# Four-layer mixture kernel on one core: set-up work moved between stages, the last attention output cut into pieces, and another order inside the attention layers

## The chip, the core and the metric

The kernel runs on one core of one Trainium2 chip as a single launch. The metric is the device time of that launch in microseconds (us). The matrix engine is TensorE (PE in the rows, PEld for its weight loads), the others are VectorE (DVE), ScalarE (ACT), GpSimd (POOL) and SyncE (SP), whose queue issues the DMAs.

## The reference, cut to what matters

The input x is 32 rows of 32 tokens of 128 numbers, so 1024 tokens. Four layers each add to it a feed-forward part of a conditioned copy of it:

```python
x = x + L0_ffn(L0_cond(x, ...))   # LoRA expert MLP, then experts mixed by a mean gate
x = x + L1_ffn(L1_cond(x, ...))   # per-row linear, then top-2 of 8 routed experts
x = x + L2_ffn(L2_cond(x, ...))   # gated experts, then a 6-layer local-attention transformer
x = x + L3_ffn(L3_cond(x, ...))   # masked softmax pooling, then top-2 of 8 routed experts

# L2_cond: 8 experts and a shared one
h_e = silu(x @ Wg[e]) * (x @ Wu[e]);  y += gate[e] * (h_e @ Wd[e])
# L2_ffn, six times (16 heads of 64, window 32):
q, k, v = split(shift_tokens(x) @ Wqkv)
q, k    = rotary(l2norm(q) * q_scale), rotary(l2norm(k) * k_scale)
x       = x + (softmax(causal(8 * q @ k.T)) @ v) @ Wo       # attention output
x       = x + (a * gelu(g)) @ W2,  a, g = split(layernorm(shift_tokens(x)) @ W1 + b1)
```

## The kernel before

Features lie on the 128 partitions and tokens along the free dimension, in two halves j = 0 and 1 of 512 tokens. Each engine has its own program, written in order by hand, and semaphores join them; there is no scheduler. An engine executes strictly in its written order, so an instruction that waits holds up all that stand behind it.

Large products are made of three rounded ones. A number is split into a high part (a rounded copy) and a low part (the number less its high part), and `product` computes high times high, low times high and high times low. Every weight and every operand so used has to be split first, by a cast and a subtraction of 128 partitions.

The stages that this change touches follow each other:

- **Routed stage** (layer 1's feed-forward, function `top2`). Sixteen units g (8 experts, 2 halves) run through up product, GELU, split, down product. VectorE's `weigh(n)` scales a unit's result and GpSimd's `add` adds it to x (`x_res`). VectorE also splits the next expert's weights (`routed_split`). Inside unit g = 8 it already splits the first expert of the next stage (`gated_split(0)`, 128x1536).
- **Gated stage** (layer 2's condition). Eighteen units g (9 experts, 2 halves), each four times a product for the gate and one for the up half, then a multiply on VectorE and a down product. Before its first unit VectorE splits x (`x_high`, `x_low`), scales x by the gates and rounds the copies (`gated_in(0)`, `gated_in(1)`), splits expert 1's weights (`gated_split(1)`) and rounds two blocks of the attention weights (`w_high`, `v` and `qk0`). GpSimd subtracts the low parts `xg_low`.
- **Attention stage**, six layers of 16 steps k; a step is a pair of heads of one half (8 steps to a half). In step k TensorE does `project(k)`, `scores(k-2)`, `weighted(k-5)` and `norms(k)`; in the first four steps of a half also two products for the values. The numbers behind k are in the table `LAGS`. The feed-forward of the half before is spread into these steps; the tables `PE_AT`, `ACT_AT` and `DVE_AT` give for each of its pieces a step of the half and a slot of that step, and the loops `layer` (TensorE) and `steps` (the others) say where a slot stands. `scores(k)` is followed by `front(k)` on VectorE, the exponential on ScalarE (`exponents`), `sums` on VectorE, `shares` on GpSimd, a transposition `turned` on VectorE, four DMAs that place the blocks, and `weighted(k)` on TensorE; ScalarE's `gather` copies its result out.
- **Ends of the attention stage.** Ahead of it VectorE clears the buffer `pbd` (tile name `w`), waits for the gated stage's result `v` (tile name `y`), clears the first token's column in `xs_high` and `xs_low`, and splits the shifted v (`split_shifted`), while GpSimd subtracts the low parts of the two blocks of attention weights (`split_weights`). After the last step of layer 5 TensorE drains: steps 16 to 20 hold only `weighted` and `scores`, and then the whole attention output of half 1 (`attention_out(l, 1, 0, 8)`, eight head pairs), the layer norm and the feed-forward of that half run one after the other.

Tile names in the rows: `region_h` holds hidden units, the heads' outputs and rotated keys; `scratch` and `region_a` are shared by many; `ps` is PSUM; `l2w` and `w_high`/`w_low` are the attention layers' weights.

Of the kernel before, what the change touches and what calls it, by code (L numbers as in the profile page):

```python
# [15 lines left out]
P = 128  # L16
# [7 lines left out]
E = 8  # L24
# [25 lines left out]
ACT_AT = dict(square=(5, 3), scale=(6, 0), gates=(6, 5), high=(7, 5), v=(12, 5), qk0=(13, 5), qk1=(2, 5))  # L50
DVE_AT = dict(attended=(5, 1), apply=(5, 4), ups=((7, 0), (7, 3), (7, 3)), out=(7, 4))
# [37 lines left out]
def program(nc, x_d, ids_d, types_d, const_d, small_d, w0_d, k16_d, k8_d, ew_d, l1_d, gw_d, l2_d, l3_d, out_d):  # L89
    with ExitStack() as ctx:  # L90
# [258 lines left out]
        def _(pe):  # L349
# [346 lines left out]

            def between(l, k, slot):
                if k >= STEPS:
                    return
# [49 lines left out]
            attention_out(l, 1, 0, HP)  # L749
# [43 lines left out]
        def _(act):  # L793
# [62 lines left out]
            top2(r1)  # L856

# [103 lines left out]
            def steps(l, first, end):  # L961
                for k in range(first, end):
                    feed_forward(l, k, 0)
                    if live(l, k, "exps"):
                        exponents(*of(l, k, "exps"))
                    feed_forward(l, k, 1)
                    if k < STEPS:
                        squares(l, k)
                    feed_forward(l, k, 2)
                    if live(l, k, "logs"):  # L970
                        norm_logs(*of(l, k, "logs"))
                    if live(l, k, "inverse"):
                        inverse_norms(*of(l, k, "inverse"))
                    if k < STEPS and k % HP < TH:
                        values(l, k // HP, 2 * (k % HP))
                    feed_forward(l, k, 3)
                    feed_forward(l, k, 4)
# [3 lines left out]
                    if k < STEPS and k % HP < TH:  # L981
                        values(l, k // HP, 2 * (k % HP) + 1)

            nc.scalar.preload_act_table_set("natural_log_exp_and_others")
# [34 lines left out]
        def _(dve):  # L1019
# [139 lines left out]
            def top2(r):  # L1159
# [43 lines left out]
                for g in range(FIRST_BY_DVE - 1, NH * E):  # L1203
# [13 lines left out]
            top2(r1)  # L1217

            def gated_in(e):
                if e >= 2:  # L1220
                    dve.wait_ge(S["c2_u"], (e - 1) * NH * FC)
                for j in range(NH):
                    if e == 0:
                        dve.wait_ge(R1["add"], (E - 1) * NH + j + 1)
                        nc.vector.tensor_copy(half(x_high, j), half(x_res, j)).then_inc(S["c2_xh"], 1)
                        dve.wait_ge(S["c2_xh"], j + 1)
                        tt(half(x_low, j), half(x_res, j), half(x_high, j), ALU.subtract).then_inc(S["c2_xl"], 1)
                    gate = gate_c[:, e * ROWS + j * HR:e * ROWS + (j + 1) * HR]
                    tt(by_row(half(xgs[:, e % 2, :], j)), by_row(half(x_res, j)), per_row(gate), ALU.mult)\
                        .then_inc(S["xg_whole"], 1)  # L1230
                    dve.wait_ge(S["xg_whole"], XG_MIXED + e * NH + j + 1)
                    nc.vector.tensor_copy(half(xg_high[:, e % 2, :], j), half(xgs[:, e % 2, :], j)).then_inc(S["xg_high"], 1)

            gated_in(0)
# [438 lines left out]
```

## Time and profile before

| what | us |
|---|---|
| median of the runs | 1325.66 (1320.65 to 1328.88, 3 runs) |
| the profiled execution's own time | 1325.82 |
| its span, first to last instruction | 1324.0 |
| TensorE busy in the span | 1216.8 |
| VectorE busy | 956.4 |
| GpSimd busy | 833.1 |
| ScalarE busy | 693.4 |

The profiled execution lies 0.16 us above the median, and 1.8 us of it lie outside its span. In the trace the routed stage of layer 1 ends at 280.4 us, the gated stage runs from 285.7 to 445.5, the attention stage from 449.7 to 1238, and the last layer follows. TensorE's busy time is an upper view of its work, since the ends of its pipelined products are modelled; where it is idle, it is idle.

### The profile page before, as it was taken

The numbers are of one execution on the slowest core, as the hardware profiler recorded it, in microseconds if no ns is written. First come the engines' busy times: TensorE is split into PE (matmuls) and PEld (weight loads), VectorE is DVE, ScalarE is ACT, GpSimd is POOL, SyncE is SP. The second block draws the span as 40 slices with busy tenths as digits, with TensorE's granted clock in tenths as the row PEclk, the third lists the DMA queues.
The fourth block names the chain that finished last, engine by engine and source line by source line (L and its number), as shares of the span: only waits on it lengthen the run. The fifth ranks groups of instructions, "written<-read, shape, count | busy, mean of one in ns | idle before, by whom it ended". The sixth has DMA issues, their size and how long they took to land.

```text
span 1324.0 us, 35980 instructions
## 1 busy us (share of the span) xinstructions
PE 1216.8 (92%) x14352; PEld 813.7 (61%) x14352; DVE 956.4 (72%) x1979; ACT 693.4 (52%) x1215; POOL 833.1 (63%) x690
## 2 busy tenths in 40 slices
PE   8899999969999789999989998999899989996687
PEld 4586668757888556565656565565556565653465
DVE  2584458876776688788778877887878787873476
ACT  1002058845555466556555665666565655651375
POOL 0243443237888799796868786878677877760043
PEclk9897999989999899999999999999999989997799
DMA  8001000030110012022211221122111211201000
GB/s 348 0 1 48 25 1 1 1 146 25 48 48 25 0 19 55 15 42 49 53 33 21 53 51 33 20 53 52 34 37 36 49 35 34 39 15 17 1 1 16
DMA packets 112711, 52.23 MB, mean 39 GB/s; under 512 B 105624, under 2 KB 106520, under 8 KB 111920
## 3 DMA queue, kind: packets, MB, share of 16 engines
q1 hardware_dynamic: 112560, 49.97, 14.6%
q8 instruction: 125, 2.05, 0.7%
q14 instruction: 26, 0.21, 0.1%
HBM read 36.83 MB, written 0.52 MB: 28 GB/s over the span
## 4 chain that ended last, share of the span: by engine, by line
PE 78%; DVE 7%; issue 5%; POOL 5%; ACT 3%; DMA 1%; SPq 0%; POOLq 0%; DVEq 0%
PE ps L351 77%; POOL x_res L1443 1%; ACT scratch L795 1%; DVE scratch L1021 1%; POOL ghid_low L1443 1%; POOL scratch L1443 1%; ACT region_h L795 1%; DVE y L1024 1%; POOL region_h L1443 1%; ACT xs_high L795 0%; DMA w<-in_w 0%; PE ps L459 0%; DVE srow L1021 0%; DVE ps L1021 0%; DVE smax L1304 0%
## 5 line engine op out<-in xcount | busy, mean ns | idle before, releaser
L795 ACT ACTIVATE scratch<-ps 128x512 f32<-128x512 f32 x310 | 181.7, 597 | 215.5 <-PE ps L351 192.5
L1443 POOL TENSOR_TENSOR ghid_low<-region_h,ghid_high 128x512 fp32r<-128x512 f32 x94 | 129.8, 1407 | 122.1 <-ACT ghid_high L795 120.8
L1443 POOL TENSOR_TENSOR swp_odd<-swp_odd,trig 128x512 f32<-128x512 f32 x96 | 123.0, 1281 | 53.7 <-DVE swp_odd L1285 53.7
L795 ACT ACTIVATE region_h<-ps 128x512 f32<-128x512 f32 x144 | 85.3, 594 | 119.8 <-PE ps L351 118.1
L1443 POOL TENSOR_TENSOR scratch<-scratch,trig 128x512 f32<-128x512 f32 x96 | 122.6, 1277 | 33.9 <-DVE scratch L1285 33.7
L1443 POOL TENSOR_TENSOR x_res<-x_res,scratch 128x512 f32<-128x512 f32 x48 | 64.8, 1353 | 120.8 <-DVE scratch L1024 88.7
L351 PEld LDWEIGHTS ps<-w,region_a 128*64 128x64 f32 x1536 | 86.3, 142 | 57.4 <-issue 56.3
L351 PE MATMUL ps<-w,region_a 128*64 128x128 f32 x1536 | 110.2, 288 | 9.4 <-DMA w<-probt 7.5
L351 PE MATMUL ps<-xs_high,w_high 128*128 128x512 f32 x192 | 88.1, 459 | 24.8 <-issue 15.1
L351 PE MATMUL ps<-scratch,const 128*32 128x64 f32 (+1 forms) x3096 | 93.9, 256 | 11.1 <-DVE scratch L1285 4.6
L1443 POOL TENSOR_TENSOR probn<-prob,srec 128x256 f32<-128x256 f32 x96 | 59.2, 616 | 68.5 <-DVE srec L1317 68.2
L795 ACT ACTIVATE ghid_high<-region_h 128x512 fp32r<-128x512 f32 x168 | 101.7, 628 | 0.0
L1443 POOL TENSOR_TENSOR xg_low<-scratch,xg_high 128x512 fp32r<-128x512 f32 x34 | 51.8, 1532 | 72.2 <-DVE xg_high L1105 68.1
L351 PEld LDWEIGHTS ps<-scratch,const 128*32 128x32 f32 (+1 forms) x3096 | 49.2, 107 | 74.1 <-issue 48.8
L351 PE MATMUL ps<-region_h,l2w 128*128 128x512 f32 x192 | 88.8, 607 | 0.8 <-ACT region_h L795 0.8
L351 PE MATMUL ps<-scratch,l2w 128*128 128x512 f32 x144 | 77.0, 635 | 10.3 <-ACT scratch L795 8.1
L1021 DVE TENSOR_TENSOR ghid_low<-region_h,ghid_high 128x512 fp32r<-128x512 f32 x82 | 56.2, 723 | 32.5 <-ACT ghid_high L795 32.5
L795 ACT ACTIVATE region_a<-ps 128x512 f32<-128x512 f32 x96 | 56.5, 589 | 43.2 <-PE ps L351 43.1
L351 PE MATMUL ps<-xs_high,w_low 128*128 128x512 f32 x192 | 77.9, 406 | 0.0
L351 PE MATMUL ps<-xs_low,w_high 128*128 128x512 f32 x192 | 77.5, 415 | 0.0
L1021 DVE TENSOR_TENSOR region_h<-ps,trig 128x512 f32<-128x512 f32 x96 | 65.2, 679 | 14.2 <-ACT scratch L795 14.0
L1285 DVE STREAM_SHUFFLE swp_odd<-ps 128x512 f32<-128x512 f32 x96 | 71.2, 741 | 0.0
(221 smaller groups left out, 3161.3 us busy)
## 6 DMA issues: line engine op xcount, KB each, us to landing
l2w<-in_l SPq DMA_DIRECT2D x24, 512.0 KB, 4.1
region_a<-in_gw SPq DMA_DIRECT2D x9, 768.0 KB, 4.3
w<-probt SPq DMA_DIRECT2D x192, 32.0 KB, 2.0
w<-probt_odd SPq DMA_DIRECT2D x192, 32.0 KB, 2.0
region_b<-in_l SPq DMA_DIRECT2D x1, 4612.0 KB, 25.3
region_a<-in_ew SPq DMA_DIRECT2D x2, 2048.0 KB, 12.6
l2w<-in_l SPq DMA_DIRECT2D x6, 384.0 KB, 3.7
region_b<-in_l SPq DMA_DIRECT2D x1, 2068.0 KB, 7.7
```

Source lines behind the costliest of these rows:

```text
L351: return nc.tensor.matmul(out, lhsT, rhs, start=start, stop=stop, **kw)
L795: return nc.scalar.activation(out, in_, func, **kw)
L1021: return nc.vector.tensor_tensor(out, a, b, op)
L1024: return nc.vector.scalar_tensor_tensor(out, a, s, b, op0, op1)
L1285: nc.vector.stream_shuffle(swp[k % 2][:, q, :], b, SWAP).then_inc(S["a_swp"], 1)
L1443: return nc.gpsimd.tensor_tensor(out, a, b, op)
```

## The change

Five things change; no computation is added or left out.

1. **Routed stage into gated stage.** ScalarE, not VectorE, rounds `x_high`. VectorE's work for expert 0 on half 0 (`gated_first(0)`) stands before its last `weigh`, and that of half 1 behind it. `gated_split(1)` goes into unit g = 11 of the routed stage (`g in (E, E + 3)`), and the clearing of `pbd` into unit g = 13.
2. **First attention weights.** The blocks `v` and `qk0` of layer 0 are rounded and subtracted on VectorE (`first_split`) at the start of the gated stage's last two units; GpSimd does neither.
3. **Gated stage into attention stage.** ScalarE loads its table before it copies v, and makes the unshifted rows of `xs_high`; VectorE waits for both halves of the result (`c2_out`) and then clears the columns and splits.
4. **Last attention output.** A new function `last_output` forms the head pairs of half 1 of the last layer in steps 16 to 20 (pairs 0-1, 2-3, 4, 5, 6), and only pair 7 is left for the end.
5. **Order in the layers.** On TensorE, slots 0 and 1 now stand before `weighted`, slot 2 between `weighted` and `scores`, slot 3 behind it, and the tables move some pieces. On ScalarE the feed-forward's slots, the value copies, `inverse_norms` (now of step k-2) and `norm_logs` change places; on VectorE `sums` comes before slot 0 and `turn` before slot 2.

```diff
-LAGS = dict(logs=1, inverse=1, scores=2, front=2, exps=3, sums=3, shares=3, turned=4, weighted=5, gather=5)
-WEIGHTED_AT = 1
-PE_AT = dict(out=((4, 0), (4, 2), (4, 3), (4, 3)), centre=(5, 1), var=(5, 2), gates=((6, 0), (6, 2), (6, 2)), ups=((6, 3), (7, 0), (7, 2)), down=(7, 2))
+LAGS = dict(logs=1, inverse=2, scores=2, front=2, exps=3, sums=3, shares=3, turned=4, weighted=5, gather=5)
+WEIGHTED_AT = 2
+PE_AT = dict(out=((3, 3), (4, 1), (4, 3), (4, 3)), centre=(5, 0), var=(5, 3), gates=((6, 2), (6, 3), (6, 3)), ups=((6, 3), (7, 0), (7, 3)), down=(7, 3))
...
+            def last_output(l, k, slot):
+                if slot == 0:
+                    first = min(2 * (k - STEPS), k - STEPS + 2)
+                    if first == 0:
+                        pe.wait_ge(S["f_v2"], l * NH + 1)
+                    attention_out(l, NH - 1, first, min(2 * (k - STEPS) + 2, k - STEPS + 3))
+
             def between(l, k, slot):
                 if k >= STEPS:
-                    return
+                    return last_output(l, k, slot)
...
                     between(l, k, 0)
+                    between(l, k, 1)
                     if live(l, k, "weighted"):
                         cleared(l, k)
                         weighted(*of(l, k, "weighted"))
-                    between(l, k, 1)
+                    between(l, k, 2)
                     if live(l, k, "scores"):
                         scores(*of(l, k, "scores"))
-                    between(l, k, 2)
                     between(l, k, 3)
...
-            attention_out(l, 1, 0, HP)
+            attention_out(l, 1, HP - 1, HP)
...
             top2(r1)
+            for j in range(NH):
+                act.wait_ge(R1["add"], (E - 1) * NH + j + 1)
+                activate(half(x_high, j), half(x_res, j), ACT.Copy).then_inc(S["c2_xh"], 1)
...
+            nc.scalar.preload_act_table_set("natural_log_exp_and_others")
             for j in range(NH):
                 act.wait_ge(S["c2_out"], j + 1)
                 activate(half(v, j), bank(6 + j), ACT.Copy).then_inc(S["c2_v"], 1)
+                act.wait_ge(S["c2_out"], NH)
+                act.wait_ge(S["c2_v"], j + 1)
+                activate(half(xs_high, j)[0:DH, :], half(v, j)[0:DH, :], ACT.Copy).then_inc(S["a_xh"], 1)
...
-                    if r is r1 and g == E:
-                        gated_split(0)
+                    if r is r1 and g in (E, E + 3):
+                        gated_split((g - E) // 3)
+                    if r is r1 and g == E + 5:
+                        link(nc.vector.memset(pbd, 0.0))
                 weigh(NH * E - 2)
+                if r is r1:
+                    gated_first(0)
                 weigh(NH * E - 1)
...
+            def gated_first(j):
+                dve.wait_ge(R1["add"], (E - 1) * NH + j + 1)
+                gated_half(0, j)
+                dve.wait_ge(S["c2_xh"], j + 1)
+                tt(half(x_low, j), half(x_res, j), half(x_high, j), ALU.subtract).then_inc(S["c2_xl"], 1)
...
+            def first_split(n):
+                dve.wait_ge(S["in_w" + n], 16)
+                a, b = l2_parts["w" + n]
+                nc.vector.tensor_copy(w_high[:, a:b], l2w[:, a:b]).then_inc(S["split_h"], 1)
+                dve.wait_ge(S["split_h"], list(SPLITS).index(n) + 1)
+                tt(w_low[:, a:b], l2w[:, a:b], w_high[:, a:b], ALU.subtract).then_inc(S["split_" + n], 1)
+
+            top2(r1)
+            gated_first(1)
             gated_in(1)
...
             for g in range(GU):
                 e, j = divmod(g, NH)
+                if g in (GU - 2, GU - 1):
+                    first_split(("v", "qk0")[g - GU + 2])
...
-            link(nc.vector.memset(pbd, 0.0))
-            dve.wait_ge(S["c2_v"], 1)
+            dve.wait_ge(S["c2_out"], NH)
```

`gated_half(e, j)` is the scaling by the gate and the rounding that stood in `gated_in`.

VectorE between the routed stage's last scalings (the first row) and the gated stage's multiplies (the last), before:

```order
L1024 SCALAR_TENSOR_TENSOR scratch<-ps,small,scratch 128x512 x3
L1225 CAST x_high<-x_res 128x512
L1021 TENSOR_TENSOR x_low<-x_res,x_high 128x512
L1021 TENSOR_TENSOR scratch<-x_res,gate_c 128x512
L1232 CAST xg_high<-scratch 128x512
...
L1143 CAST gw_high<-region_a 128x1536
L1021 TENSOR_TENSOR gw_low<-region_a,gw_high 128x1536
L1241 CAST w_high<-l2w 128x1024 x2
L1021 TENSOR_TENSOR region_h<-scratch,ps 128x512 x8
```

The same place after:

```order
L1037 SCALAR_TENSOR_TENSOR scratch<-ps,small,scratch 128x512 x2
L1034 TENSOR_TENSOR scratch<-x_res,gate_c 128x512
L1239 CAST xg_high<-scratch 128x512
L1034 TENSOR_TENSOR x_low<-x_res,x_high 128x512
L1037 SCALAR_TENSOR_TENSOR scratch<-ps,small,scratch 128x512
...
L1034 TENSOR_TENSOR region_h<-scratch,ps 128x512 x8
```

The roundings of x, the split of expert 1's weights (`gw_high`, `gw_low`) and the two casts of attention weights are gone from this place, and one half's preparation stands before the last scaling.

TensorE in step 5 of a half, from the last projection product (first row) over `weighted` (`w,region_a`), the centring of the layer norm (`u,const`) and `scores` (`constb` and `k_inv`) to the variance (`scratch,const`), before:

```order
L351 MATMUL ps<-xs_low,w_high 128x512
L623 REGISTER_ALU
L351 MATMUL ps<-w,region_a 64x128 x8
L646 REGISTER_ALU
L351 MATMUL ps<-u,const 128x512
L351 MATMUL ps<-constb 128x128 x2
L351 MATMUL ps<-k_inv 32x32 x32
L351 MATMUL ps<-scratch,const 128x512
```

And after:

```order
L351 MATMUL ps<-xs_low,w_high 128x512
L646 REGISTER_ALU
L351 MATMUL ps<-u,const 128x512
L623 REGISTER_ALU
L351 MATMUL ps<-w,region_a 64x128 x8
L351 MATMUL ps<-constb 128x128 x2
L351 MATMUL ps<-k_inv 32x32 x32
L351 MATMUL ps<-scratch,const 128x512
```

The centring has moved ahead of `weighted`; in step 6 the first gate product has moved the other way, behind it, and in steps 0 to 3 the second value product from behind `scores` to ahead of it.

TensorE after the last full step of the last layer, to the centring of half 1 (`u,const`); `region_h,l2w` is the attention output, one instruction for each head pair. Before:

```order
L351 MATMUL ps<-w,region_a 64x128 x8
L351 MATMUL ps<-constb 128x128 x2
L351 MATMUL ps<-region_h 32x32 x32
L351 MATMUL ps<-w,region_a 64x128 x8
L351 MATMUL ps<-constb 128x128 x2
L351 MATMUL ps<-k_inv 32x32 x32
L351 MATMUL ps<-w,region_a 64x128 x24
L351 MATMUL ps<-region_h,l2w 128x512 x8
L351 MATMUL ps<-u,const 128x512
```

And after, from step 17 on (step 16 has two pairs ahead of its `weighted` as well):

```order
L351 MATMUL ps<-region_h,l2w 128x512 x2
L351 MATMUL ps<-w,region_a 64x128 x8
L351 MATMUL ps<-constb 128x128 x2
L351 MATMUL ps<-k_inv 32x32 x32
L351 MATMUL ps<-region_h,l2w 128x512
L351 MATMUL ps<-w,region_a 64x128 x8
L351 MATMUL ps<-region_h,l2w 128x512
L351 MATMUL ps<-w,region_a 64x128 x8
L351 MATMUL ps<-region_h,l2w 128x512
L351 MATMUL ps<-w,region_a 64x128 x8
L351 MATMUL ps<-region_h,l2w 128x512
L351 MATMUL ps<-u,const 128x512
```

Seven of the eight pairs have moved in front of a `weighted`, and one is left ahead of the centring.

## Rows read from the trace of the kernel before

**Rows 1.** The chain that ended last, shares of the span by engine.

```profile
PE 78%; DVE 7%; issue 5%; POOL 5%; ACT 3%; DMA 1%; SPq 0%; POOLq 0%; DVEq 0%
```

**Rows 2.** TensorE's waits, 502.7 to 1195 us: total, times, longest.

```profile
PE ps L351 <- ACT scratch L795: 8.1, 11, 0.7
...
PE ps L351 <- ACT region_h L795: 4.1, 11, 0.4
```

**Rows 3.** Stretches of TensorE: length, busy (matmuls), granted clock, DMA share, GB/s.

```profile
296.70:299.95 3.25, 3.19 (x8) 0.50 0.00 0
300.00:425.00 125.00, 125.00 (x537) 1.00 0.11 38
1197.70:1214.70 17.00, 11.23 (x132) 0.50 0.15 24
```

**Rows 4.** Timeline, routed into gated stage: start, duration, instruction, idle before and releaser.

```profile
277.32 2.54 POOL L1443 TENSOR_TENSOR x_res<-x_res,scratch 128x512 f32<-128x512 f32 x2 [4.50 <-DVE scratch L1024]
...
280.36 0.75 DVE L1024 SCALAR_TENSOR_TENSOR scratch<-ps,small,scratch 128x512 f32<-128x512 f32 x1 [2.46 <-PE ps L351]
...
281.48 1.63 DVE L1021 TENSOR_TENSOR x_low<-x_res,x_high 128x512 fp32r<-128x512 f32 x1
...
285.73 0.77 PE L351 MATMUL ps<-x_high,gw_high 128*128 128x512 f32 x1 [5.41 <-POOL xg_low L1443]
...
294.82 1.28 DVE L1241 CAST w_high<-l2w 128x1024 fp32r<-128x1024 f32 x2
...
296.75 0.80 PE L351 MATMUL ps<-x_high,gw_high 128*128 128x512 f32 x1 [4.78 <-DVE region_h L1021]
```

**Rows 5.** Timeline inside the routed stage, ahead of and behind `gated_split(0)` of unit 8.

```profile
229.57 0.88 DVE L1021 TENSOR_TENSOR ghid_low<-region_h,ghid_high 128x512 fp32r<-128x512 f32 x1 [1.04 <-ACT ghid_high L795]
...
239.84 0.50 PE L351 MATMUL ps<-u_high,rw_high 128*128 128x512 f32 x1 [1.12 <-DVE rw_low L1021]
```

**Rows 6.** Timeline of VectorE: the first multiply of the gated stage's unit 16.

```profile
427.38 0.69 DVE L1021 TENSOR_TENSOR region_h<-scratch,ps 128x512 f32<-128x512 f32 x1 [3.51 <-PE ps L351]
```

**Rows 7.** Timeline, gated into attention stage.

```profile
444.16 4.69 POOL L1443 TENSOR_TENSOR w_low<-l2w,w_high 128x1024 fp32r<-128x1024 f32 x2
444.31 2.29 DVE L1395 CAST xs_low<-w 64x32 fp32r<-64x32 f32 x1
...
446.64 2.49 DVE L1259 CAST xs_high<-y 64x512 fp32r<-64x512 f32 x1
...
449.72 0.47 PE L351 MATMUL ps<-xs_high,w_high 128*128 128x512 f32 x1 [4.25 <-DVE xs_high L1260]
...
450.92 0.41 DVE L1259 CAST xs_high<-y 64x512 fp32r<-64x512 f32 x1
...
453.67 0.69 DVE L1021 TENSOR_TENSOR scratch<-ps,trig 128x512 f32<-128x512 f32 x1
```

**Rows 8.** Stretch of one step: length, then PE, PEld, DVE, ACT, POOL busy, clock, DMA.

```profile
752.93:758.79 5.86, 5.86 (x135) 4.18 (x127) 5.56 (x16) 4.16 (x8) 5.70 (x6) 1.00 0.37 105
```

**Rows 9.** Timeline of steps 1, 5 and 6 of a half in the layer loop.

```profile
757.13 0.50 PE L351 MATMUL ps<-w_high,xs_high 128*128 128x512 f32 x1
...
758.03 0.83 PE L351 MATMUL ps<-scratch,const 128*32 128x64 f32 x32
...
788.07 1.89 PE L351 MATMUL ps<-scratch,const 128*128 128x512 f32 x34 [0.38 <-ACT region_h L795]
...
794.30 1.28 ACT L924 ACT_TABLE_LOAD   x1
...
796.34 1.98 PE L351 MATMUL ps<-scratch,l2w 128*128 128x512 f32 x4 [0.74 <-ACT scratch L795]
```

**Rows 10.** Timeline of TensorE in the drain of the last layer.

```profile
1197.31 1.66 PE L351 MATMUL ps<-w,region_a 128*64 128x128 f32 x16 [4.46 <-DMA w<-probt]
...
1209.06 1.97 PE L351 MATMUL ps<-w,region_a 128*64 128x128 f32 x16 [0.69 <-ACT region_h L795]
...
1211.82 8.56 PE L351 MATMUL ps<-region_h,l2w 128*128 128x512 f32 x16 [0.79 <-ACT region_h L795]
```

More of the change, by code:

```diff
@@ L963, in steps @@
                     feed_forward(l, k, 0)
+                    feed_forward(l, k, 1)
+                    feed_forward(l, k, 2)
+                    feed_forward(l, k, 3)
                     if live(l, k, "exps"):
                         exponents(*of(l, k, "exps"))
-                    feed_forward(l, k, 1)
                     if k < STEPS:
                         squares(l, k)
-                    feed_forward(l, k, 2)
+                    if k < STEPS and k % HP < TH:
+                        values(l, k // HP, 2 * (k % HP))
+                    if live(l, k, "inverse"):
+                        inverse_norms(*of(l, k, "inverse"))
                     if live(l, k, "logs"):
                         norm_logs(*of(l, k, "logs"))
-                    if live(l, k, "inverse"):
-                        inverse_norms(*of(l, k, "inverse"))
+                    feed_forward(l, k, 4)
                     if k < STEPS and k % HP < TH:
-                        values(l, k // HP, 2 * (k % HP))
-                    feed_forward(l, k, 3)
-                    feed_forward(l, k, 4)
+                        values(l, k // HP, 2 * (k % HP) + 1)
                     if live(l, k, "gather"):
@@ L1211, in top2, with gated_half @@
                     weigh(g - 2)
-                    if r is r1 and g == E:
-                        gated_split(0)
+                    if r is r1 and g in (E, E + 3):
+                        gated_split((g - E) // 3)
+                    if r is r1 and g == E + 5:
+                        link(nc.vector.memset(pbd, 0.0))
                 weigh(NH * E - 2)
+                if r is r1:
+                    gated_first(0)
                 weigh(NH * E - 1)
-            top2(r1)
+            def gated_half(e, j):
+                gate = gate_c[:, e * ROWS + j * HR:e * ROWS + (j + 1) * HR]
+                tt(by_row(half(xgs[:, e % 2, :], j)), by_row(half(x_res, j)), per_row(gate), ALU.mult)\
+                    .then_inc(S["xg_whole"], 1)
+                dve.wait_ge(S["xg_whole"], XG_MIXED + e * NH + j + 1)
+                nc.vector.tensor_copy(half(xg_high[:, e % 2, :], j), half(xgs[:, e % 2, :], j)).then_inc(S["xg_high"], 1)
+            def gated_first(j):
[3 more added lines that the diff above has]
+                tt(half(x_low, j), half(x_res, j), half(x_high, j), ALU.subtract).then_inc(S["c2_xl"], 1)
             def gated_in(e):
@@ L1222, in gated_in @@
                 for j in range(NH):
[L1223 to L1234, printed above, removed]
-            gated_in(1)
-            gated_split(1)
-            for n, at in SPLITS.items():
-                if at >= SPLIT_AT:
-                    dve.wait_ge(S["in_w" + n], 16)
-                    a, b = l2_parts["w" + n]
-                    nc.vector.tensor_copy(w_high[:, a:b], l2w[:, a:b]).then_inc(S["split_h"], 1)
+                    gated_half(e, j)
+            def first_split(n):
[6 more added lines that the diff above has]
+            gated_first(1)
+            gated_in(1)
             for g in range(GU):
                 e, j = divmod(g, NH)
+                if g in (GU - 2, GU - 1):
+                    first_split(("v", "qk0")[g - GU + 2])
                 for c in range(FC):
@@ L1257, in split_shifted @@
                 high, low = half(xs_high, j), half(xs_low, j)
-                if isinstance(l, int) and l == 0:
-                    nc.vector.tensor_copy(high[0:DH, :], half(v, j)[0:DH, :]).then_inc(S["a_xh"], 1)
                 nc.vector.tensor_copy(by_row(high)[DH:P, :, 1:SEQ], by_row(half(v, j))[DH:P, :, 0:SEQ - 1])\
@@ L1540, in _ @@
             pool.wait_ge(S["in_const"], 80)
-            for n, at in SPLITS.items():
-                if at >= SPLIT_AT:
-                    split_weights(0, n)
             steps(0, 0, SPLIT_AT)
```

13 lines of the change are left out of this document (5 added, 8 removed).

## The prediction

> **What bounds the kernel now.** I read the chain of waits first: TensorE holds 78% of it [rows 1], so TensorE's idle time and its clock are what a change of order can win. Next come TensorE's own waits, and then the timeline at each place where it stood still. A reader should find four kinds of places.
>
> From the routed into the gated stage TensorE stands twice, 5.41 us for GpSimd's low part of the scaled x and 4.78 us for VectorE's first multiply [rows 4]. From the gated into the attention stage it stands 4.25 us [rows 7]. In the layers it waits 11 times (once in each half that carries a feed-forward) for ScalarE ahead of the variance and 11 times ahead of the third gate product, 4.1 and 8.1 us in all [rows 2]. In the drain of the last layer it waits for DMAs and for ScalarE, and then forms the eight head pairs in one run of 8.56 us [rows 10].
>
> The clock belongs to these idle times: behind the 4.78 us wait 8 matmuls took 3.19 us at a granted clock of 0.50, the 1.2 GHz level, where 537 took 125 us at 1.00 [rows 3], 0.40 against 0.23 us each.
>
> **Part 1, routed into gated stage.** GpSimd's addition for unit 14 ends at 277.32 + 2.54 = 279.86 [rows 4]. There `gated_first(0)` begins: a scaling, a cast, a subtraction. I price a 128x512 operation at 0.75 (the `weigh` at 280.36) and an undisturbed cast at 0.41 [rows 7], together 1.9, so the last `weigh` runs at 281.8 instead of 280.36, its addition (1.27, half of 2.54) ends at 283.8, and GpSimd's low part, which stands behind it and costs the same, at 285.1. The first gated product starts near 285.3, where it started at 285.73: the first wait hardly changes, because GpSimd's queue, not VectorE's, ends it.
>
> The second wait is where the gain lies. Behind 283.8 VectorE has a scaling, a cast and a subtraction for half 1 and two scalings and casts for expert 1, and then the first multiply. Undisturbed that is 0.75 + 0.41 + 0.75 + 2 x 1.16 = 4.2, with the multiply at 288.8. If GpSimd's subtractions stretch each cast and subtraction to 1.63, as they did `x_low` [rows 4], it is 8.8, with the multiply at 293.3. TensorE's first 18 products ran from 285.73 to 296.75 - 4.78 = 291.97, 6.2 us; from 285.3 they end at 291.5. The fourth group so starts between 291.5 and 293.3 instead of 296.75, 3.4 to 5.2 us earlier; I take 4.8, near the undisturbed end, since only some of the five meet a GpSimd instruction. With no long wait the clock doesn't fall, which gives 8 x 0.17 = 1.4. What left this place (the split of expert 1's weights, the two casts of 1.28) is no loss here.
>
> It has to run elsewhere. `gated_split(0)` cost TensorE 1.12 in unit 8, because `routed_split` of unit 9 is queued behind it and the next up product waits for that [rows 5]. `gated_split(1)` stands behind unit 11, an odd one: the next unit has no weight split, and VectorE waits 1.04 there for ScalarE anyway [rows 5]. I take nothing, and up to 1.1 for it and 1.1 for the clearing in unit 13. Sum: 6.2 saved, from 1.2 to 6.6.
>
> **Part 2, first attention weights.** Each block costs VectorE a cast of 0.64 (half of 1.28 [rows 4]) and a subtraction of at most what GpSimd took, 2.35 (half of 4.69 [rows 7]), 3.0 in all. VectorE is idle for 3.51 us ahead of the first multiply of unit 16 [rows 6] and as long ahead of unit 17's. The idle time covers it; without it the multiplies, ScalarE's rounding and GpSimd's low parts would slip by as much.
>
> **Part 3, gated into attention stage.** TensorE's last product ends at 445.5. VectorE then clears two columns and does in order what it did between 449.13 (446.64 + 2.49) and 453.67, less the 0.41 cast that ScalarE takes over: 4.1 us. The clears decide. The second took 2.29 beside GpSimd's two subtractions, which lasted until 448.85, and so did the cast behind it with 2.49; the same cast took 0.41 at 450.92, when GpSimd was free [rows 7]. In the new order GpSimd has nothing left there. At 0.41 or less each, the first rotation starts at 445.5 + 0.8 + 4.1 = 450.4 or earlier instead of 453.67, 3.3 to 3.7 us. If 2.29 were the clear's own cost, it would start at 454.2, 0.6 later than before. I take 3.4, by the cast that shows both lengths.
>
> The Trainium skill, "SBUF — State Buffer", section "SBUF: two separate sides", says that VectorE and GpSimd share a pair of ports as a lock: whoever starts first holds it for its whole instruction, and the other waits. By that rule the clears shrink to their own length and the gain is 3.7; without it there would be a loss of 0.6. The trace agrees with it (2.49 against 0.41).
>
> ScalarE's table load now comes before the copies of v, in a time when it waited for TensorE; I give it nothing. What is late next is VectorE's and GpSimd's chain of the first half layer, which only shifts.
>
> **Part 4, the drain.** Seven of eight pairs leave the end, 7 x 1.07 = 7.5 us. Pairs 2 and 3 fill the 4.46 us wait for the DMA [rows 10]. Pairs 0 and 1 stand in front of `weighted(11)` and push `scores(14)` by 2 us, which `scores(15)` doesn't see, since it waits for the same DMA as before. But pairs 5 and 6 wait for ScalarE's copy of the head before and stand in front of the next `weighted`, on the path: at 1.07 each up to 2.1 back, at the low clock that held from 1197.7 to 1214.7 [rows 3] up to 3.4. And the run of 8.56 us was what brought the clock back at 1214.7; without it the centring and the variance (four matmul instructions) may run at half speed, 4 x 0.43 = 1.7. Against that, a busier TensorE around 1195 may keep the clock up at `weighted(12)`. I take 6.0, from 3.0 to 8.5.
>
> **Part 5, the layers.** With the centring ahead of `weighted`, ScalarE has its square done earlier, and the variance waits only for the copy of the head, which ScalarE now does after the same number of instructions: I expect half of the wait to go. With the first gate product behind `weighted`, that head's copy, the table load of 1.28 and the first GELU behind it [rows 9] start earlier, but ScalarE's two norm instructions still stand ahead of the copy. The waits are 0.37 and 0.74 in a half, 12.2 in all [rows 2]. I take 0.55 a half, 11 x 0.55 = 6.0, from 0 to 12.2; the loss on the other side is the rival below. The value product ahead of `scores` moves the same work by 758.03 - 757.13 = 0.90 us [rows 9]; I cost it at nothing, because VectorE, busy for 5.56 of a step's 5.86 us [rows 8], still has 0.30 to catch up with.
>
> **Sum.** 6.2 + 3.4 + 6.0 + 6.0 = 21.6, from 1325.82, the profiled execution's own time: **1304.2 us**. That execution lies 0.16 above the median, so the same number stands against the runs.
>
> **Rivals.** *VectorE becomes the bound (slower).* In steps 1 to 3 of each of 12 halves `scores` ends 0.90 later, and `front`, the exponential, `sums` and the next `turn` hang on it before `norms` can run. If this loop is longer than a step of 5.86, the whole 0.90 comes back in every such step: 36 x 0.90 = 32.4, the layers' gain is gone, and the time is 1325.8 - 15.6 + 32.4 = 1342.6. It decides when VectorE's push exceeds its 0.30 of spare time. For it: TensorE, VectorE and GpSimd are all near full there [rows 8]. Against it: the norms stood 0.90 behind `scores` and now follow directly, at the same time in the step.
>
> *Half of that (no change).* A third of the push, 0.30, stays in each step, 10.8, and the layers win nothing: 1325.8 - 15.6 + 10.8 = 1321.0.
>
> *The waits move instead of going (little change).* The splits stall the routed stage twice (2.2), the drain's pairs run at the low clock (3.0 saved), and the layers win 2: 4.0 + 3.4 + 3.0 + 2.0 = 12.4, 1313.4.
>
> **How the numbers follow.** A measurement of this kernel tells about 1%, 13.3 us, from no change. My forecast has 0.73, with its own range from 1295 (all upper ends: 6.6 + 3.7 + 8.5 + 12.2 = 31.0) to 1312; the waits that move 0.09, half the push 0.13, VectorE as the bound 0.05. Faster by over 1% is 0.73, within 1% 0.22, slower 0.05. The range for 8 in 10 reaches from 1295 to 1320; it leaves out the slower rival, about half of the case at 1321, and a little at the lower end.
>
> **What would show it.** Part 1: the wait for VectorE's multiply near 292 gone or under 1.5 us, the wait ahead of the first gated product still about 5, no new TensorE wait over 1 us in units 12 to 14. Part 3: clears well under 0.5 us, and 4.9 us or less from the last gated product to the first rotation. Part 4: from `weighted(12)` to the centring some 6 us less, with pairs 5 and 6 between the last `weighted`. Part 5: the waits for ScalarE at about half of 12.2, steps 0 to 3 still 5.86. I am wrong if those steps grow, if GpSimd shows idle time in front of them while VectorE is full, or if the drain is no shorter because its DMAs set the pace.

## The result, and the profile after

Over 20 runs each the changed kernel took 1316.65 us and the kernel before 1327.18; the ratio is 0.9934, with a 95% interval of 0.9917 to 0.9950. By the ratio, which is used throughout, that is 8.7 us faster, from 6.6 to 11.0, where 21.6 were forecast (the two medians differ by 10.5). The time lies inside the stated range, but the gain is 0.4 of the forecast one. The profiled execution of the changed kernel took 1320.5 us (span 1318.7), 3.9 above its median, so its trace shows 5.3 us of gain in the span.

Where these 5.3 us come from is read from the starts of TensorE's stages in the two traces. The attention stage starts at 440.60 instead of 449.72, 9.1 earlier. Step 7 of half 1 of the last layer, just ahead of the drain, starts at 1184.67 instead of 1182.09, 2.6 later: the layers lost 11.7. From there to the centring of the layer norm it takes 30.7 instead of 39.8, 9.0 less, and from the centring to the end 1.1 more. This is one execution of each kernel; what the parts are worth over many runs is priced by the experiments below, and the loss in the layers comes out smaller there.

**Seams.** The timeline of the changed kernel at the two seams (start, duration, instruction, idle before and releaser), against [rows 4] and [rows 7]:

```profile
285.72 0.77 PE L351 MATMUL ps<-x_high,gw_high 128*128 128x512 f32 x1 [4.66 <-POOL xg_low L1463]
...
418.67 2.20 DVE L1034 TENSOR_TENSOR w_low<-l2w,w_high 128x1024 fp32r<-128x1024 f32 x1
...
421.45 0.69 DVE L1034 TENSOR_TENSOR region_h<-scratch,ps 128x512 f32<-128x512 f32 x1 [0.57 <-PE ps L351]
...
439.58 0.19 DVE L1415 CAST xs_high<-w 64x32 fp32r<-64x32 f32 x1 [4.85 <-PE ps L351]
439.81 0.19 DVE L1415 CAST xs_low<-w 64x32 fp32r<-64x32 f32 x1
440.04 0.42 DVE L1281 CAST xs_high<-y 64x496 fp32r<-64x496 f32 x1
...
440.60 0.47 PE L351 MATMUL ps<-xs_high,w_high 128*128 128x512 f32 x1 [1.05 <-DVE xs_high L1281]
...
444.19 0.69 DVE L1034 TENSOR_TENSOR scratch<-ps,trig 128x512 f32<-128x512 f32 x1
```

The first gated product starts where it did, behind a wait of 4.66 us for GpSimd; the 4.78 us wait behind it is gone. VectorE's multiply of unit 16 still waits for TensorE (0.57), so the weight split ahead of it is covered. The column clears take 0.19 us each instead of 0.86 and 2.29, and the first rotation starts at 444.19 instead of 453.67.

**Layers.** TensorE's waits from 495 to 1150 us (total, times, longest), against [rows 2]; ten of the eleven halves with a feed-forward lie in this window:

```profile
PE ps L351 <- issue: 24.4, 15, 4.0
PE ps L351 <- DVE y L1034: 7.2, 4, 2.0
PE ps L351 <- ACT xs_high L802: 5.4, 6, 0.9
PE ps L351 <- ACT scratch L802: 2.2, 10, 0.2
```

The two waits for ScalarE that the change aimed at are down from 11.2 to 2.2 in these ten halves, and from 12.2 to 2.4 in all eleven. In their place stand 7.2 us for y, which VectorE writes, and 24.4 of "issue", in which TensorE waits for nothing that the profile shows. Before, in the same window, "issue" was:

```profile
PE ps L351 <- issue: 15.5, 5, 4.0
```

Nearly all of that stood at the start of a layer, where TensorE's program branches back. The new waits lie inside the norms. Four pieces of timeline follow: TensorE in the half that starts at 607.07, VectorE at its loop's branch in the kernel before, the same place in the changed kernel, and TensorE at the centring behind it.

```profile
619.30 0.39 PE L351 MATMUL ps<-k_inv 64*32 64x32 f32 x22
619.64 0.82 PE L351 MATMUL ps<-scratch,const 128*32 128x64 f32 x29
621.24 0.41 PE L351 MATMUL ps<-scratch,const 64*32 64x128 f32 x3 [0.78 <-issue]
```

```profile
645.70 0.45 DVE L1323 STREAM_TRANSPOSE probt<-probn 128x256 f32<-128x256 f32 x1 [0.27 <-issue]
```

```profile
637.26 0.42 DVE L1034 TENSOR_TENSOR srow<-ps,smax 128x256 f32<-128x256 f32 x1
642.96 0.45 DVE L1344 STREAM_TRANSPOSE probt<-probn 128x256 f32<-128x256 f32 x1 [5.27 <-issue]
```

```profile
651.71 1.10 PE L351 MATMUL ps<-u,const 128*128 128x512 f32 x2 [2.00 <-DVE y L1034]
```

TensorE stops after 29 of the 32 matmuls of the norms, in the middle of work that needs nothing new. VectorE stands 5.27 us at the place where its program branches back to the start of its loop; the same place took 0.27 before. It does so in all four repetitions (5.27, 4.91, 4.89, 5.21), and about 9 us after the stall ends TensorE's centring waits for VectorE's y.

The profile's section on DMA queues points at the cause. Its lines for the transfers that load instructions (packets, MB, share), before and after:

```profile
q8 instruction: 125, 2.05, 0.7%
q14 instruction: 26, 0.21, 0.1%
```

```profile
q8 instruction: 125, 2.05, 0.7%
q14 instruction: 46, 0.38, 0.1%
```

Queue q8 brings TensorE's instructions (16 KB at a time, 125 transfers for 14352 matmuls and their weight loads; e8 below shows that it is TensorE's), q14 those of other engines (8 KB), VectorE among them, as e1 shows. The changed kernel loads 20 blocks more on q14, though VectorE's loop has the same length as before (363 instructions in both traces). Only the place has changed: VectorE executes 702 instructions ahead of its loop instead of 705. Each of its four stalls ended 1.9 us after a transfer on q14 began. On q8 the number of transfers is the same, so for TensorE only the timing speaks so far: each stall inside the norms ended 2.3 to 2.9 us after a transfer on q8 began.

The starts of the steps on TensorE, taken from both traces, show where the time went (length of steps 0 to 7, then the half, in us; an even half is half 0 of a layer, an odd one half 1):

```
even half at 685: before 7.38 5.85 5.85 5.85 11.34 6.72 9.12  9.75 | 61.87
                  after  7.35 5.78 5.78 7.79  9.62 6.37 8.48  9.75 | 60.91
odd half at 747:  before 6.14 5.85 7.20 5.84 11.34 6.72 9.12 12.84 | 65.05
                  after  7.52 6.69 7.37 7.68  9.62 8.05 8.48 12.28 | 67.70
```

Even halves gain about 1 us in steps 5 and 6, where the two waits for ScalarE stood (14.85 instead of 15.84); steps 3 and 4 have exchanged attention output. In the two even halves that follow, step 0 took that back (8.30 and 8.34 instead of 7.42 and 7.24): the granted clock stood at 1.2 GHz for 6.8 us behind TensorE's branch there, where it was 3.4 us before. In odd halves steps 0 and 1 lose to the stalls in the norms, and step 5 to the wait for y.

**Drain.** The timeline of TensorE, against [rows 10]:

```profile
1199.92 1.09 PE L351 MATMUL ps<-w,region_a 128*64 128x128 f32 x16 [0.42 <-DMA w<-probt]
...
1204.84 1.09 PE L351 MATMUL ps<-w,region_a 128*64 128x128 f32 x16 [1.87 <-DMA w<-probt_odd]
1206.62 1.13 PE L351 MATMUL ps<-region_h,l2w 128*128 128x512 f32 x2 [0.69 <-ACT region_h L802]
1208.18 1.09 PE L351 MATMUL ps<-w,region_a 128*64 128x128 f32 x16 [0.43 <-DMA w<-probt]
1209.96 1.13 PE L351 MATMUL ps<-region_h,l2w 128*128 128x512 f32 x2 [0.69 <-ACT region_h L802]
...
1212.81 1.13 PE L351 MATMUL ps<-region_h,l2w 128*128 128x512 f32 x2 [0.70 <-ACT region_h L802]
1215.41 1.12 PE L351 MATMUL ps<-u,const 128*128 128x512 f32 x2 [1.48 <-DVE u L1034]
```

From `weighted(12)` to the centring it takes 15.5 us instead of 24.6. Pairs 5 (1206.62) and 6 (1209.96) each stand behind a wait of 0.69 for ScalarE, as the prediction had it. Only pair 6 is on the path here: behind pair 5 the next `weighted` still waits 0.43 for a DMA.

### The profile page after: what moved, and what is told of

The parts are those of the page before. It is cut to its first block, busy times and chain, and to the rows that moved or that the text cites. A ratio compares the mean times of both kernels' runs of the same rounds, so it can differ in the third digit from the quotient of the medians.

```text
span 1318.7 us, 35980 instructions
## 1 busy us (share of the span) xinstructions
PE 1217.4 (92%) x14352; PEld 814.1 (62%) x14352; DVE 952.4 (72%) x1977; ACT 683.6 (52%) x1219; POOL 834.4 (63%) x688
## 4 chain that ended last, share of the span: by engine, by line
PE 67%; issue 13%; DVE 9%; POOL 5%; ACT 4%; DMA 1%; SPq 0%; POOLq 0%; DVEq 0%
PE ps L351 67%; POOL x_res L1463 3%; POOL ghid_low L1463 2%; ACT scratch L802 1%; DVE scratch L1034 1%; DVE ps L1034 1%; DVE smax L1325 1%; ACT region_h L802 1%; DVE srow L1034 1%; DVE scratch L1306 1%; DVE ps L1037 1%; DVE y L1037 1%; ACT xs_high L802 0%; DMA w<-in_w 0%; ACT norm L802 0%
## 5 line engine op out<-in xcount | busy, mean ns | idle before, releaser
L1463 POOL TENSOR_TENSOR x_res<-x_res,scratch 128x512 f32<-128x512 f32 x48 | 69.3, 1447 | 117.8 <-DVE scratch L1037 85.7
L351 PE MATMUL ps<-scratch,const 128*32 128x64 f32 (+1 forms) x3096 | 97.9, 256 | 18.4 <-issue 9.9
L802 ACT ACTIVATE prob<-srow 128x256 f32<-128x256 f32 x97 | 40.3, 415 | 122.4 <-DVE srow L1034 119.5
L351 PE MATMUL ps<-region_h,l2w 128*128 128x512 f32 x192 | 91.5, 607 | 2.4 <-ACT region_h L802 2.1
```

Source lines behind the costliest of these rows:

```text
L351: return nc.tensor.matmul(out, lhsT, rhs, start=start, stop=stop, **kw)
L802: return nc.scalar.activation(out, in_, func, **kw)
L1463: return nc.gpsimd.tensor_tensor(out, a, b, op)
```

## The experiments

Theory 1: the layers' new order is better, and it loses because two programs wait for their own instructions. VectorE's loop lies at a place from which its start is no longer held when it branches back, and TensorE reaches the end of an instruction block in the middle of a run of short matmuls. Rival: the order itself makes VectorE late. Two shifts that add only instructions that do nothing, at the start of the program, tell them apart.

**e1, VectorE's program three places later.**

```diff
+            for _ in range(6):
+                dve.wait_ge(S["in_k16"], 16)
             dve.wait_ge(S["in_x_w0"], 32)
```

Two such waits make one instruction: six of them add three to VectorE's count in the trace.

> The changed kernel with three more instructions on VectorE at its start (six waits that are already met), so that VectorE's layer loop stands three instruction places later, as far from the start as in the kernel before. Nothing else moves. Theory 1 (VectorE's loop lies so that its first instructions are no longer held when the loop branches back, and are loaded again, 4.9 to 5.3 us in each of four repetitions): the branch takes about 0.3 us again, TensorE's four waits for y ahead of the centring (7.2 us in all) go, and with the low clock behind them the kernel gets 6 to 9 us faster, 0.987 to 0.989 of the kernel before. Rival (VectorE is late there because of its new order, sums ahead of the attention output): nothing changes, 0.9934, and the four waits stay.

Measured: 0.9881 (0.9837 to 0.9925), 1307.96 us. VectorE at its branch, and TensorE's waits in the layers:

```profile
631.74 0.42 DVE L1034 TENSOR_TENSOR srow<-ps,smax 128x256 f32<-128x256 f32 x1
632.44 0.45 DVE L1346 STREAM_TRANSPOSE probt<-probn 128x256 f32<-128x256 f32 x1 [0.28 <-issue]
```

```profile
PE ps L351 <- issue: 23.9, 15, 3.9
PE ps L351 <- ACT xs_high L802: 5.4, 6, 0.9
PE ps L351 <- ACT scratch L802: 2.1, 10, 0.2
```

The branch costs 0.28 again, the wait for y is gone, and q14 is back at 26 packets. Three instructions that do nothing are worth 0.0053, 7 us; the intervals of the two kernels overlap a little, but the four waits that are gone make 7.2. The rival falls.

**e2, the value product back behind the scores.**

```diff
-                if s < TH and slot in (0, 2):
+                if s < TH and slot in (0, 3):
```

> The changed kernel with the second value product of steps 0 to 3 put back behind the scores, ahead of the norms, as it stood before; all else as changed. Theory 1 (TensorE's new stalls inside the norms, 1.15, 0.78 and 0.37 us in an odd half, are a late load of instructions: scores and norms now follow each other directly, 96 short matmuls that are used up faster than the next block arrives): the stalls inside the norms go, about 2 us in each of five odd halves, 0.984 to 0.987 of the kernel before; VectorE's 5 us at its loop branch stay. Rival (the scores come 0.90 later by the change and VectorE cannot make that up): steps 0 to 3 get faster in even halves too, by up to 0.9 a step. Second rival (the stalls are only where the program happens to lie): no change, 0.9934.

Measured: 0.9930 (0.9904 to 0.9957), no change. TensorE's waits:

```profile
PE ps L351 <- issue: 16.8, 10, 3.6
PE ps L351 <- ACT region_a L802: 6.6, 9, 0.8
PE ps L351 <- DVE y L1034: 5.9, 4, 1.6
```

The stalls in the norms shrank ("issue" from 24.4 to 16.8, of which 14.0 stand at the starts of four layers). But a new wait of 0.7 to 0.8 us for ScalarE's copy of the values stands ahead of the attention output, 6.6 in all, steps 1 and 2 of even halves are at 5.85 instead of 5.78, and step 3 is at 8.59 instead of 7.79. So the short matmuls in a row do let the longer stalls in, as theory 1 said (0.35 to 0.62 us are left, five times), and the place of the value product was still right. The expected gain did not come, since I had not seen what the product would push.

**e3, both programs shifted.** e1's waits on VectorE, and 64 waits on TensorE behind its first products:

```diff
             m.then_inc(S["l0_lora"], 1)
+            for _ in range(64):
+                pe.wait_ge(S["in_k16"], 16)
```

> The changed kernel in its own order, with VectorE's three instructions of the first run and 32 more instructions on TensorE at its start (64 waits that are already met), so that the ends of TensorE's instruction blocks fall 16 matmuls earlier in its layer loop, out of the last norms of steps 0 to 2. Theory 1 (both losses are a matter of where the loops lie): the stalls inside the norms and the four waits for y go, 14 to 18 us faster than the changed kernel, 0.980 to 0.984 of the kernel before, 1300 to 1304 us. Rival (the order itself costs it, on VectorE or TensorE): no better than the first run.

Measured: 0.9797 (0.9760 to 0.9835), 1296.88 us. TensorE's waits in the layers:

```profile
PE ps L351 <- issue: 14.4, 4, 3.9
PE ps L351 <- ACT xs_high L804: 5.4, 6, 0.9
PE ps L351 <- ACT scratch L804: 2.1, 10, 0.2
```

No wait inside the norms is left, only the four at the starts of layers. The order of the layers is untouched, so the 0.0137 between the changed kernel and this one, 18 us, is what the place of the instructions cost. The waits themselves make 17.2 of it (24.4 - 14.4 = 10.0 of "issue" and 7.2 for y); the changed kernel's trace also shows the granted clock at the 1.2 GHz level (0.50) behind some of them, as in this stretch behind the stalls that ended at 614.32, 621.24 and 628.63 (length, busy, clock, DMA share, GB/s):

```profile
628.95:632.30 3.35, 3.35 (x23) 0.50 0.09 15
```

**e4, the kernel before with its VectorE loop moved.** The same waits, 80 of them.

> The kernel before with 40 more instructions on VectorE at its start (80 waits that are already met), so that its layer loop spans one instruction block more than it did. Nothing else changes. Theory 1: VectorE's branch back, 0.33 us before, takes 2 to 5 us, and the kernel gets slower by 2 to 8 us, 1.002 to 1.006. Rival (the new order makes VectorE late): no change, 1.000, the branch stays at 0.33 us.

Measured: 0.9993 (0.9973 to 1.0013), no change, although VectorE's branch does take longer and q14 moves 47 packets:

```profile
642.28 0.42 DVE L1021 TENSOR_TENSOR srow<-ps,smax 128x256 f32<-128x256 f32 x1
646.47 0.45 DVE L1325 STREAM_TRANSPOSE probt<-probn 128x256 f32<-128x256 f32 x1 [3.76 <-issue]
```

The stall came as theory 1 said; its price did not. TensorE has no wait for y in this trace. In the old order the attention output had slack on VectorE, and 3.76 us (4.02 at most) fit in it. So the 7 us of e1 need both: the loop at the wrong place, and the new order. Which part of the order takes the slack is tried in e6.

**e5, the old drain in the kernel of e3.** `between` returns at once behind the last step, and `attention_out(l, 1, 0, HP)` stands at the end again.

> The kernel of the third run (changed order, both loops shifted, 0.9797 of the kernel before) with the old last attention output: all eight head pairs of half 1 in one run behind the last weighted. This leaves seams and layers as they are and prices the drain alone. Prediction's term: 6.0 us lost, 0.9842. Reading of the two traces (9.0 us up to the centring, less 1.1 behind it at the lower clock): 7.9 us lost, 0.9857. Rival (the DMAs set the pace of the drain and the pairs were hidden anyway): under 2 us, 0.981.

Measured: 0.9805 (0.9766 to 0.9844) against 0.9797, about 1 us, with intervals of 5 us to either side. The traces show what is given back. TensorE from the centring to the last layer's first products (length, busy, granted clock), first with the new drain (e3), then with the old (e5):

```profile
1192.47:1212.90 20.43, 15.86 (x24) 0.68 0.00 0
```

```profile
1193.57:1209.00 15.43, 10.85 (x24) 1.00 0.00 0
```

Up to the centring the new drain is 8.5 us shorter (32.96 against 41.50 from step 7). Behind it the same 24 matmuls took 5.0 more, at a mean clock of 0.68 instead of 1.00, so 3.5 are left. In e5 the clock had come back to 2.4 GHz at 1186.7, within the run of eight products; in e3, without the run, it was at 1.2 GHz from 1192.1 to 1205.7.

**e6, the centring back behind `weighted`,** in the changed kernel, unshifted: `centre=(5, 2)` for `(5, 0)`.

> The changed kernel, no instruction shifted, with the centring of the layer norm put back behind weighted (PE_AT centre slot 2 for slot 0). VectorE's loop branch still takes 5 us. Theory (the branch costs time only because the new order left VectorE's attention output no slack: the kernel before with such a branch lost nothing): the four waits for y, 1.6 to 2.0 us each, shrink by the 1.1 us of weighted, 4 to 5 us gained, 0.9897 to 0.990, if ScalarE's wait ahead of the variance does not come back (0.37 us in 11 halves, 4.1 us). Rival (the wait has nothing to do with the centring's place and only moves to the next instruction that needs VectorE): 0.9934, no change.

Measured: 0.9925 (0.9899 to 0.9951), no change. Of TensorE's waits:

```profile
PE ps L351 <- ACT region_h L802: 3.8, 10, 0.4
PE ps L351 <- DVE y L1034: 2.8, 4, 0.9
```

The wait for y shrank from 7.2 to 2.8, as expected, and the wait ahead of the variance came back with 3.8. The condition in the expectation held: what the one place gives, the other takes. So the larger part of the wait for y comes with the centring's place, and 2.8 us stay with the rest of the order.

**e7, the old order of the layers with the new seams and drain,** VectorE's loop at its old place. All five tables and the loops `layer` and `steps` are those of before.

> The changed kernel with the order of the layers as before (all tables and the loops of TensorE, ScalarE and VectorE), VectorE's layer loop at the same place as in the kernel before; seams and drain as changed. This prices the seams and the drain together, and by the difference to the third run (0.9797) the layers' order without the stalls. Reading of the traces: seams 9.5 and drain 7.9, 17.4 us, 0.987, and so 9 to 10 us for the order of the layers. By the prediction's terms: 9.6 and 6.0, 15.6 us, 0.988. Rival (part of the seams' gain is given back later): above 0.990.

Measured: 0.9896 (0.9863 to 0.9929), 13.8 us for seams and drain. Against e3 the new order is then worth 0.0099, 13 us, once nothing stalls.

**e8, TensorE's layers written out,** on e3.

```diff
-            with pe.Fori(1, DEPTH) as l:
+            for l in range(1, DEPTH):
                 layer(l)
```

> The kernel of the third run with TensorE's loop over the layers written out, five layers one after the other, so that TensorE never branches back; the other engines keep their loops. Theory (the 3.4 to 4.0 us in which TensorE waits for nothing that the profile shows, at the start of four layers, is the load of instructions behind its branch): these go, 14 to 16 us, and some halves get the stalls inside the norms of 1 to 2 us, since the block ends now fall elsewhere in each layer: 0.968 to 0.974, 1283 to 1291 us. Rival (another engine is just as late at these places): 0.9797, no change.

Measured: 0.9640 (0.9597 to 0.9683), 1278.53 us, the fastest of all. Its waits in the layers:

```profile
PE ps L351 <- ACT xs_high L804: 8.5, 10, 0.9
PE ps L351 <- ACT scratch L804: 2.4, 11, 0.2
PE ps L351 <- issue: 1.1, 4, 0.5
```

The 14.4 us at the starts of the layers are gone but for the 3.1 in all (8.5 instead of 5.4) that TensorE now waits there for ScalarE. Queue q8 moved 114 packets instead of 125, though the layers' products are the same. The granted clock stays at 1.00 from 450.5 to 1163.8. The expected stalls of 1 to 2 us in the norms did not appear; the longest "issue" wait left is 0.5.

**e9, the new drain alone,** on the kernel before.

> The kernel before with the new drain alone (last_output, pair 7 left for the end). It prices the drain where no stall of the layers comes into it. Prediction's term, 6.0 us: 0.9955. The two traces, 9.0 us up to the centring less 1.1 behind it: 0.994. Theory from the fifth run (old drain in the shifted kernel, only 0.0008 slower): the run of eight products also brought the clock back to 2.4 GHz ahead of the centring, and without it most of the gain is paid out again behind the centring at 1.2 GHz: 1 to 3 us, 0.998 to 0.999.

Measured: 0.9967 (0.9949 to 0.9984), 4.4 us. In the trace it takes 34.58 from step 7 to the centring instead of 39.77, 5.2 less. In the stretch from there to the end of the feed-forward, before and in this run, the same 22 matmuls were busy for 2.5 more:

```profile
1221.80:1238.30 16.50, 11.94 (x22) 0.90 0.00 0
```

```profile
1218.64:1236.50 17.86, 14.40 (x22) 0.67 0.00 0
```

That leaves 2.7. The rest of the 4.4 us by which the two spans differ from step 7 on lies in the last layer, which the change doesn't touch, so that the spans agree with the medians is in part luck.

**e10, the seams alone,** on the kernel before (e7 with the old drain).

> The kernel before with the two seams as changed (routed into gated, first attention weights, gated into attention); drain and layers' order as before, VectorE's layer loop at the same place as before. Prediction's terms 6.2 and 3.4, 9.6 us: 0.9928; the two traces, in which the attention stage starts 9.1 us earlier: 0.993. Rival (part of it is given back in layer 0, where VectorE and GpSimd are late anyway): 4 to 6 us, 0.9955 to 0.997.

Measured: 0.9932 (0.9910 to 0.9954), 9.0 us, by the interval 6.1 to 11.9. Nothing is seen to be given back.

**e11, the kernel before with TensorE's layers written out.** The edit of e8.

> The kernel before with TensorE's loop over the layers written out; nothing else changes. Theory (3.5 to 4.0 us at the start of each of four layers are the load of instructions behind TensorE's branch, of which 0.9 us would be waited for ScalarE anyway, with a stretch at the lower clock behind each): 12 us of waits and some 5 of clock, 0.986 to 0.988. Rival (the eighth run won by the place of the instructions, not by the branch): 0.995 or more.

Measured: 0.9848 (0.9817 to 0.9879), 20 us, more than the 17 that I had put together. TensorE's branch cost the kernel before more than the medians give seams and drain together (13.4 by e9 and e10, 13.8 by e7).

**e12, the old drain in the kernel of e8.**

> The kernel of the eighth run (seams, drain and order as changed, loops shifted, TensorE's layers written out, 0.964) with the old drain. A second price for the drain, in another neighbourhood: prediction's 6.0 us gives 0.9685, the two traces 0.970, the theory that the clock takes most of it back 0.965 to 0.9665.

Measured: 0.9697 (0.9670 to 0.9724), so 0.0057, 7.5 us for the drain here; in the two profiled executions the time from step 7 of the last half to the end differs by 4.0 (7.3 won up to the centring, 3.3 given back behind it). Behind the centring the clock was 1.00 with the old drain (10.93 us busy) and 0.73 with the new one (14.21). Between e5 (1), e9 (4.4) and e12 (7.5) the intervals are too wide to fix a number for each neighbourhood; e9 is the one with the narrowest interval. The three pairs of traces, read from step 7 to the last layer, are closer to each other: 3.5, 2.7 and 3.9.

## Why the prediction was wrong, step by step

**Part 1 and Part 3, the seams: right.** 6.2 + 3.4 = 9.6 were predicted; e10 measured 9.0, the traces 9.5 at the first rotation. The parts are right too: the last gated product ends at 439.55 instead of 445.5 (6.0), the rest is 3.5. The first wait hardly changed (4.66 for 5.41), the second went, no new TensorE wait appeared in the routed stage, where the longest, 1.1, is the old one. The clears took 0.19 once GpSimd was quiet, which fits the rule of the Trainium skill, "SBUF — State Buffer", section "SBUF: two separate sides", that the prediction weighed; no run separates that rule from another way in which GpSimd's work could stretch VectorE's.

**Part 2: right.** The split of 2.20 us is covered (0.57 of idle time left ahead of unit 16).

**Part 4, the drain: mechanism right, 6.0 somewhat large.** e9 gives 4.4, inside the stated 3.0 to 8.5. Up to the centring four pairs of traces won 9.0 (the changed kernel), 8.5 (e3 and e5), 5.2 (e9) and 7.3 (e8 and e12). The loss of clock behind the centring, priced at 1.7, was 1.1, 5.0, 2.5 and 3.3 in the same pairs, so it was sized too small in three of the four.

**Part 5, the layers: this is the step that failed.** Its term was +6.0, "from 0 to 12.2". By 8.7 - 9.0 - 4.4 it was -4.7 in the kernel as changed, and by e7, which has the same seams and drain (0.9896 against 0.9934), -5.0. The 11.7 of the first pair of traces is the same loss in single executions, where the drain also won more. Two things were wrong, in opposite directions:
- The order was worth more than I took. "I expect half of the wait to go" was too careful: 12.2 us of waits fell to 2.4, and e3 against e7 gives 13 us, with an interval of about 7 to either side, for the term of 6.0.
- The place of the instructions was not in the sum at all: it stood there at nothing, without a reason. Moving code changes where a loop begins and where a block of instructions ends. e1 and e3 price the first at 7 us and both at 18; without the stalls (e3) the whole change is worth 27 us, more than the 21.6 of the forecast. The "issue" waits at the starts of the layers, 15.5 us in the trace of the kernel before, were a hint that the prediction did not take up.

"I cost it at nothing, because VectorE [...] still has 0.30 to catch up with" looked at the wrong engine. The value product ahead of the scores did not push VectorE: steps 1 and 2 of even halves fell from 5.85 to 5.78, so the slower rival and the half push did not happen in any step. What the move did was to put the scores' and the norms' short matmuls in one row on TensorE, 0.9 us of long matmuls less to cover a late block. The sign that the prediction named, "steps 0 to 3 still 5.86", shows it: steps 0 and 1 of the odd half shown above grew from 6.14 and 5.85 to 7.52 and 6.69, and those of the even half did not. The third rival, waits that move, came near the time (1313.4) by luck: the routed stage did not stall, and the layers did not win 2 but lost.

**What is shown and what is not.** That the place of the loops costs the 18 us is shown by e1 and e3, which add only waits that are already met. That the missing thing is the instructions themselves is read from the transfers: q14 moved 46 or 47 packets in the four kernels in which VectorE stalls at its branch (the changed one, e2, e4, e6) and 26 in the other ten; q8 moved 125 with TensorE's loop and 114 without (e8, e11, e12); and in the changed kernel the stalls end 1.9 us (VectorE) and 2.3 to 2.9 us (TensorE inside the norms) after a transfer begins. The Trainium skill, "Runtime: NRT & Kernel Launch", section "Instruction fetch mechanics", says that a taken branch whose target is not among the held blocks waits for a load; VectorE's 5.27 against 0.28 agrees. The same section calls the crossing of a block mostly hidden; TensorE's 0.4 to 1.4 us stalls without a branch show where it was not. How many blocks an engine holds was not measured.

## What to carry to other kernels

Look at idle time that the profile puts down to "issue", on every engine, and at the profile's instruction queues, before pricing a change of order: with hardware loops, a few instructions more or less ahead of the loop can cost most of what the edit gives, here 18 of 27 us. Test it by shifting the program with a few waits that are already met, and write out the loop of the engine that bounds the kernel if its branch shows a wait. Price a new wait by what slack is left on the engine behind it: four stalls of about 4 us were free in the old order (e4), and four of about 5 us cost 7 us in the new one (e1).

## What the runs showed of the hardware that I had not expected

- VectorE's branch back took 0.28 us of idle time or about 5 us, for the same loop of 363 instructions, after a shift by three instructions (e1 against the changed kernel).
- Straight code can wait for its own instructions: 0.4 to 1.4 us on TensorE, where some 96 matmuls of about 0.01 to 0.03 us each followed each other (64 took 0.76, 32 took 0.83).
- With TensorE's loop written out (e8) the granted clock held 1.00 for 713 us; with the loop (e3) it fell to the 1.2 GHz level behind each of the four branches.
